# Query and key projections of a two-layer graph attention kernel, issued by column strips of 32

### What does this kernel compute?

```python
q = (x @ Wq.T).reshape(B, N, 12, 32)
k = (x @ Wk.T).reshape(B, N, 12, 32)
v = (x @ Wv.T + bv).reshape(B, N, 12, 32)
a = jnp.einsum('bnhd,bmhd->bhnm', q, k) * 384 ** -0.5 + bias[:, None]
a = jnp.where(jnp.all(a == 0, axis=-1)[..., None], -jnp.inf, a)
p = jnp.nan_to_num(jax.nn.softmax(a, axis=-1))
o = jnp.einsum('bhnm,bmhd->bnhd', p, v).reshape(B, N, 384)
x = layernorm(x + o @ Wo.T + bo)
```

### What was edited?

In project(), each matmul with 128 weight columns becomes four with 32, each writing 32 partitions of ps_shared. Their contraction (128 rows), their 512 moving columns and the order of k stay. Values and output projections are as before.

```diff
+STRIP = 32
                 for k in here:
-                    last = nc.tensor.matmul(ps_shared[:], w_qk[g][:, int(is_key), k, :],
-                                            x_turned[:, k, HALF * (j % 2):HALF * (j % 2 + 1)],
-                                            start=(k == 0), stop=(k == KT - 1))
+                    for c in range(0, P, STRIP):
+                        last = nc.tensor.matmul(ps_shared[c:c + STRIP, :], w_qk[g][:, int(is_key), k, c:c + STRIP],
+                                                x_turned[:, k, HALF * (j % 2):HALF * (j % 2 + 1)],
+                                                start=(k == 0), stop=(k == KT - 1))
```

### Where does the old version spend its time?

One profiled execution on the slowest core, in us unless ns is written; L12 is line 12 of the kernel. 1 busy time (PEld: TensorE's weight loads), 2 busy tenths in 40 slices (PEclk: granted clock), 3 DMA queues, 4 the chain that ended last, 5 costly groups with the idle time before them and its releaser, 6 DMA issues.

```text
span 4134.1 us, 91629 instructions
## 1 busy us (share of the span) xinstructions
PE 4064.5 (98%) x31104; PEld 2701.2 (65%) x31104; DVE 3279.0 (79%) x5636; ACT 2962.9 (72%) x5313; POOL 857.9 (21%) x1873
## 2 busy tenths in 40 slices
PE   6999999999999999999999999999999999999998
PEld 3666666666666666666666666666666666666665
DVE  3787878878788787887878888787887888878786
ACT  3776867767677676867768677686776867768675
POOL 1122122221122212222211222121222122211222
PEclk8999999999999999999999999999999999999999
DMA  4332333424234242333423333243332334323331
GB/s 127 85 111 74 105 93 105 120 68 110 81 103 120 69 113 81 102 112 83 119 68 102 105 91 111 74 113 95 94 109 72 107 95 108 110 74 99 94 78 37
DMA packets 268419, 394.55 MB, mean 95 GB/s; under 512 B 61200, under 2 KB 147344, under 8 KB 267920
## 3 DMA queue, kind: packets, MB, share of 16 engines
q1 hardware_dynamic: 259216, 362.07, 32.7%
q0 software_dynamic: 8704, 26.22, 1.8%
HBM read 161.56 MB, written 25.17 MB: 45 GB/s over the span
## 4 chain that ended last, share of the span: by engine, by line
PE 97%; ACT 1%; issue 1%; DVE 1%; SPq 0%; DMA 0%; POOL 0%; DVEq 0%; ACTq 0%; POOLq 0%
PE ps_turn L531 34%; PE ps_out L552 19%; PE ps_scores L519 17%; PE ps_shared L462 12%; PE ps_shared L494 6%; PE ps_shared L482 6%; PE ps_out L503 2%; PE ps_shared L472 1%; SPq L326 0%; ACT probs L631 0%; DMA x_in<-in_x 0%; DVE probs_turned L710 0%; ACT x_turned L614 0%; DMA w_even<-in_weights 0%; ACT probs_turned L640 0%
## 5 line engine op out<-in xcount | busy, mean ns | idle before, releaser
L687 DVE CUSTOM_DVE_ANT_0 probs<-ps_scores,adj_sb,factors 128x1024 f32<-128x1024 f32 x1536 | 1966.7, 1280 | 145.8 <-PE ps_scores L519 116.3
L631 ACT ACTIVATE probs<-probs,neg_max 128x1024 f32<-128x1024 f32 x1536 | 1760.0, 1146 | 116.8 <-DVE neg_max L687 113.4
L531 PEld LDWEIGHTS ps_turn<-ident,probs 128*128 128x128 f32 x12288 | 1385.6, 141 | 537.9 <-issue 378.1
L531 PE MATMUL ps_turn<-ident,probs 128*128 128x128 f32 x12288 | 1628.7, 275 | 9.1 <-ACT probs_turned L640 3.8
L640 ACT ACTIVATE probs_turned<-ps_turn 128x512 f32<-128x512 f32 x1536 | 917.7, 597 | 856.3 <-PE ps_turn L531 840.7
L710 DVE COPY probs_turned<-ps_turn 128x512 f32<-128x512 f32 x1536 | 1055.1, 687 | 463.4 <-PE ps_turn L531 448.5
L519 PE MATMUL ps_scores<-k_stack,q_stack 128*128 128x512 f32 x3072 | 1201.4, 472 | 18.9 <-issue 10.6
L552 PE MATMUL ps_out<-probs_turned,values 128*32 128x256 f32 x12288 | 821.6, 385 | 0.8 <-ACT probs_turned L640 0.8
L519 PEld LDWEIGHTS ps_scores<-k_stack,q_stack 128*128 128x128 f32 x3072 | 498.9, 191 | 166.7 <-issue 81.0
L552 PEld LDWEIGHTS ps_out<-probs_turned,values 128*32 128x32 f32 x12288 | 321.2, 109 | 412.2 <-issue 247.0
L333 POOL TENSOR_TENSOR part_lo<-part_lo,part_hi 128x512 f32<-128x512 f32 x188 | 241.8, 1286 | 1446.4 <-ACT part_hi L610 1274.5
(11 more groups left out here) (39 smaller groups left out, 1603.3 us busy)
## 6 DMA issues: line engine op xcount, KB each, us to landing
adj_sb<-in_adj SPq DMA_DIRECT2D x64, 1024.0 KB, 5.2
k_stack<-part_hi SPq DMA_DIRECT2D x768, 64.0 KB, 2.0
k_stack<-part_lo SPq DMA_DIRECT2D x768, 64.0 KB, 2.0
q_stack<-part_hi SPq DMA_DIRECT2D x760, 64.0 KB, 2.0
q_stack<-part_lo SPq DMA_DIRECT2D x760, 64.0 KB, 2.0
out<-res POOLq DMA_DIRECT2D x126, 192.0 KB, 2.5
x_in<-out SPq DMA_DIRECT2D x66, 192.0 KB, 3.4
x_in<-in_x SPq DMA_DIRECT2D x64, 192.0 KB, 3.3
```

Source lines behind the costliest of these rows:

```text
L531: last = nc.tensor.transpose(ps_turn[:, half, P * k:P * (k + 1)], probs[:, n % RING, HALF * half + P * k:HALF * half + P * (k + 1)], ident[:])
L631: nc.scalar.activation(probs[:, n % RING, :], probs[:, n % RING, :], ACT.Exp, bias=neg_max[:, c % 2, col:col + 1], scale=-1.0, accum_out=r ...
L687: nc.vector.tensor_tensor_reduce(out=probs[:, n % RING, :], in0=ps_scores[:, n % 2, :], in1=adj_sb[:, qt, :], scale=consts[:, fr.odd, 0:1] ...
```

### What were the times without the change?

| what | value |
|---|---|
| time, median of 3 (lowest, highest) | 4134.7 us (4132.7, 4135.8) |
| span of the profiled execution | 4134.1 us |
| TensorE matmul (PE) busy | 4064.5 us, 98% |
| TensorE weight load (PEld) busy | 2701.2 us, 65% |
| VectorE (DVE) busy | 3279.0 us, 79% |
| ScalarE (ACT) busy | 2962.9 us, 72% |
| GpSimd (POOL) busy | 857.9 us, 21% |
| granted clock of TensorE | 0.9 or more in 39 of 40 slices |
| matmuls in the profile | 31104 |

### What did the forecast say?

TensorE was taken to bound the kernel, with streaming unchanged; 576 projection pieces at 0.27 us for switching into and out of strips add 156 us to 4134.7, giving 4291 us. It expected 4290 us, between 4222 and 4325.

### What happened to the run time?

Run time went up by 3.7%.

| | before | after |
|---|---|---|
| time, median of 4 each (lowest, highest) | 4135.2 us (4132.7, 4137.0) | 4289.7 us (4283.8, 4292.3) |
| span of the profiled execution | 4134.1 us | 4290.5 us |
| mean granted clock of TensorE | 0.995 | 0.994 |
| PE busy | 4064.5 us | 4218.8 us |
| PEld busy | 2701.2 us | 2545.4 us |

The kernel after takes 1.0372 times as long (95% interval 1.0357 to 1.0387), 155 us more. PE's busy time grew by 154 us, the span by 156 us; the clock is the same.

What follows compares the result with a forecast made beforehand.

Steps and rivals of the forecast that it cites:

- TensorE bounds the kernel: Whole kernel: TensorE is 97% of the chain that ended last, its batches following one another without a gap.
- The streaming is unchanged: Query and key projections: four strips of 32 side by side need the same 0.86 us a piece as 128 columns.
- What costs is the switch into and out of strips, 0.29 us for a piece: Projection slots: exposed first load and last drain cost 0.29 us a piece, from weighted sum slots of 2.49 against 2.20 us.
- 576 pieces, all on the path, and 0.27 us each: Projections in 16 frames: 576 pieces, nearly all between full-width work, at 0.27 us add 156 us, all on the path.
- the entry might be cheaper where a piece follows the transposes: Pieces directly behind transposes instead of scores: entry may be cheaper, so 0.27 us a piece was taken instead of 0.29.
- have slack and only gain more: ScalarE and VectorE: they have slack and gain more, so all the added time lies on the path.
- The way to the other side: Weighted sum's 0.29 us is its own waits; strips hide loads better, 0.02 us a piece, near 4123 us; faster: 3%.

### Why was the prediction right?

The change replaced each matmul of the query and key projections (128 weight columns) by four of 32 columns, one per column strip, and the kernel went from 4135 to 4290 us, 3.7% slower. 4290 us had been predicted. A piece is a third of one projection (one block of 128 rows of its contraction), and a slot runs from the start of one item's scores to the start of the next.

**TensorE bounds the kernel.** Right: its chain is 97% of the span before and after, and its busy time grew by 154 us of the 155.

**The streaming is unchanged.** Right within 0.02 us: by the starts in the trace the two passes of a piece in four strips begin 0.45 us apart, with 128 columns 0.43 us.

**What costs is the switch into and out of strips, 0.29 us for a piece.** Right, and this is the main cause. The prediction took it from the weighted sum, which had such strips already: a slot with it took 2.49 us, one with a wide projection of equal streaming 2.20 us. After the change the projection's slot takes 2.49 us as well, with the same three parts: scores ahead 0.64 us for 0.55, the piece 1.00 for 0.86, transposes behind 0.85 for 0.79. It is the change of tile width that is paid for. With equal width TensorE loads the next weights while it streams (the load of the transposes started 0.42 us ahead of its matmul); at a change of width the load starts only when the streaming is over (0.01 us ahead). The Trainium skill, on the page "TensorEngine Tiling (Array Packing)", section Key Properties, states that a change of tiling mode drains TensorE, and the trace agrees, with 0.29 us for going in and out. The page "TensorE: Matmul & The Clock Gate" of the Trainium skill (section "Architectural detail: the array is 16× 32×32, not 1× 128×128") says that weight loads can be pulled ahead of matmuls in flight. The traces show this within one width, by those 0.42 us, and not across a change.

Three measurements set it apart from the number of instructions. With the projection cut into four matmuls of 128 moving columns each and left 128 columns wide, so that it has just as many matmuls, the kernel took 4150.6 us, 14.6 us more than before. With strips of 64, half as many matmuls, it took 4298.5 us. And with the projections placed behind the weighted sum, which is in strips already, going from 128 to 32 columns made the kernel 14.7 us faster (4417.4 to 4402.7 us) instead of 155 us slower. There the first load of a piece started 0.22 us ahead of its matmul with 32 columns, and together with it with 128.

**576 pieces, all on the path, and 0.27 us each.** The count is right; the 0.27 us has the right size for a wrong reason, and that the forecast came within 1 us of the measured time is luck. The prediction went down from 0.29 because the entry might be cheaper where a piece follows the transposes. It is the same: scores last 0.09 us longer until strips begin (0.64 for 0.55), and so do transposes with no strips ahead of them (0.97 for 0.87, medians of 31). But such a piece stands ahead of scores, and the way out costs more there, about 0.24 us against 0.20 us into transposes (0.14 in the piece and 0.06 behind it). In a stretch with two pieces behind scores and one behind transposes the three cost 0.91 us (mean of 94 such stretches), which leaves 0.33 us for the latter (0.91 - 2 x 0.29).

In the trace, 564 pieces lie behind the first scores, and the slots that hold them grew by 162 us, 0.29 us a piece. Sixteen of them stand behind strips of the weighted sum and cost nothing; their slot became 0.04 us shorter. The kernel stays below 576 x 0.29 = 167 us mainly because waits vanished elsewhere. The prediction held that ScalarE and VectorE "have slack and only gain more", without asking whether TensorE had been waiting for them, and it had, in three slots of a frame behind projections (33, 80 and 89). The timelines of ScalarE, and of PE, in one of them (a slot 33) show it; first before:

```profile
1919.60 0.67 ACT L602 ACTIVATE part_lo<-ps_shared,factors 128x512 f32<-128x512 f32 x1
1920.17 0.59 ACT L640 ACTIVATE probs_turned<-ps_turn 128x512 f32<-128x512 f32 x1
```

```profile
1920.90 1.35 PE L531 MATMUL ps_turn<-ident,probs 128*128 128x128 f32 x8
1922.09 0.81 PE L494 MATMUL ps_shared<-w_o,out_turned 128*128 128x384 f32 x2
```

Then after:

```profile
1991.52 0.59 ACT L621 ACTIVATE probs_turned<-ps_turn 128x512 f32<-128x512 f32 x1
```

```profile
1992.25 1.08 PE L512 MATMUL ps_turn<-ident,probs 128*128 128x128 f32 x8
1993.17 0.81 PE L475 MATMUL ps_shared<-w_o,out_turned 128*128 128x384 f32 x2
```

TensorE may transpose only when ScalarE has emptied the bank (its copy out of ps_turn). Before, that copy ended 0.69 us after the scores had started (1920.76 against 1920.07) and the transposes began 0.83 us after the scores; after, the copy ends 0.47 us after the scores start (1992.11 against 1991.64) and the transposes begin after 0.61 us. The batch of transposes itself shrinks as well, from 1.19 to 0.92 us (start to the start of the output projection), since its second half had waited for VectorE's copy. This slot gives back 0.49 us in every other frame (one layer of one graph), and 0.14 us or less in the rest, where only ScalarE's copy was late. The wait shows as no idle time in the page's row of PE, for the modelled ends of matmuls cover it. The three slots together give back 0.48 or 0.83 us in most frames, and 9 us over the trace. The account: 162 us in the slots with pieces, 9 us back in these, and 3.5 us more in the remaining slots and at both ends of the span make 156 us, the growth of the span.

**The way to the other side.** The prediction's strongest rival was that the weighted sum's extra 0.29 us was its own wait for moved probabilities, and that strips hide their loads better. The projections wait for no probabilities and show the same 0.29 us, so this falls.

What stays open: whether the price of a change depends on the type of the operands, which no run varied, and why the way out is 0.04 us dearer into scores than into transposes.

### What carries over to other kernels?

On TensorE read the tile width of one batch after the other, and count the changes, not the matmuls: here each narrow batch between wide ones cost 0.29 to 0.33 us however many matmuls it held. Column strips for work that fills all 128 columns anyway gained nothing in the streaming here and only added changes. If something must run in strips, narrow work of the same width next to it adds no change, but what it costs to move it there counts as well: the timetable that put the projections behind the weighted sum took over 4400 us with either width. Before summing such a price over all its places, look for places where the bounding engine waits for another one, also where the profile's busy row hides it, since there a part of the price is paid already.

### What did the runs show of the hardware that had not been expected?

- Four fp32 matmuls with four times the weight loads cost almost nothing: 0.02 to 0.03 us for a piece of eight passes over 128 moving columns (14.6 us over the kernel).
- A change between 32 and 64 columns costs too: a piece of 64 columns behind strips of 32 made its slot 3.50 us long, one of 32 columns 3.35 us.
- The way into strips costs 0.09 us behind scores of 512 moving columns as behind transposes of 128. The way out costs 0.20 us into transposes and about 0.24 us into scores, so a narrow batch between transposes and scores pays 0.33 us and one between scores and transposes 0.29 us.
- At every change of width in the traces the first load of the new width starts with its matmul (0.001 to 0.003 us ahead, medians of each kind of change); within one width it starts 0.03 to 0.43 us ahead.
